# Attention and expert layer: product with v two steps behind its scores, side jobs a step later, and expert rows sent as two bf16 planes that DMA transposes in pairs

## The chip, the core and the metric

The kernel runs on one core of a Trainium2 chip. TensorE (PE, its weight loads shown as PEld) multiplies, ScalarE (ACT), VectorE (DVE) and GpSimd (POOL) work on rows and on TensorE's results, and SyncE (SP) issues most of the DMA transfers. Each engine goes through its own list of instructions in order, and engines wait for one another by semaphores. The metric is the device time of one execution in microseconds (us), the median of several runs.

## What is computed

Eight sequences of 1024 tokens with 128 features go through an attention layer and then through a layer of eight experts, of which each token uses one. The reference, cut to that:

```python
def _L0_attn_ref(x, norm_g, Wq, Wkv, Wout, out_norm_g):
    xn = layer_norm(x, norm_g)
    q = xn @ Wq                                   # 8 heads of 64
    k, v = (xn @ Wkv)[..., :dh], (xn @ Wkv)[..., dh:]   # one head
    ...
    q, k = l2norm(q * SCALE) * rs, l2norm(k) * rs
    attn = softmax(jnp.einsum('bhid,bjd->bhij', q, k), axis=-1)
    out = jnp.einsum('bhij,bjd->bhid', attn, v)
    ...
    return layer_norm(out @ Wout, out_norm_g)

def _L0_ffn_ref(x, router_w, expert_fc, expert_proj):
    probs = softmax(jnp.einsum('btd,ed->bte', x, router_w), axis=-1)
    mask = one_hot(jnp.argmax(probs, axis=-1), E)
    h = jnp.square(jax.nn.relu(jnp.einsum('btd,edh->ebth', x, expert_fc)))
    return jnp.einsum('ebtd,bte->btd', jnp.einsum('ebth,edh->ebtd', h, expert_proj), mask)

h = _layernorm(x) * (1 + ca) + sa
x = x + ga * _L0_attn_ref(h, ...)
h = _layernorm(x) * (1 + cb) + sb
x = x + gb * _L0_ffn_ref(h, ...)
```

The inputs are float32, x is 8 x 1024 x 128, the experts' hidden size is 512. Products that need more than bf16 are split: a float32 value is the sum of a high bf16 part (its upper half) and a low one.

## The kernel before

**Tiles and macros.** The 64 tiles of 128 tokens (NT = 64, eight to a sequence b) are swept by `macro(b, par, m)`, one per tile number M = 8b + m, with eight steps s = 0 to 7 in each. Every engine has its own `macro` and runs the same sweep, so the order on each engine is written out by hand. Steps are counted through as X = 8M + s. A step handles 256 keys of one head for 512 queries.

**The attention chain.** TensorE writes the scores of step X + 2 into one of two halves of `ps_s` (`scores`, LOOK = 2, four products at L1202). ScalarE takes their exponential into a ring of four tiles `probs` (L664). VectorE subtracts the upper halves and leaves the low part `rest` (L1065). TensorE multiplies both parts with v into `ps_o` (L1394 for the high part, L1397 for the low one, sixteen products a step). The product with v of step X - 1 stands behind the scores of step X + 2. After each four steps a head is done: ScalarE copies `ps_o` to `o_raw` (L717), which must be over before the next product with v may write there (`s_ocp`); GpSimd sums (L506) and scales (L512) it.

**Side jobs.** Other tiles' work stands between, on TensorE ahead of the scores of its step: in s = 0 the projection to q, k and v for tile M + 8 (`project`, L1212 and L1214), in s = 1 the output projection for tile M - 5 (L1318) and the transpose of the second normed row `h2` of tile M - 6 (L1327), in s = 3 the router's product (L1330) and, when m % 4 = 2, the ranks of four tiles (L1335 to L1341), in s = 5 the transposes of the attention output (L1362), in s = 6 the transpose of the first normed row (L1208). VectorE and ScalarE have theirs at given steps too: the copy of `o_raw` at s = 1 and 5, the reciprocals (L1073) after them, statistics at s = 2 and 6, the q, k rows at s = 3 to 5. In the first sequence (b = 0) the experts' weights are also prepared, among it the low parts of `fc_sb` on GpSimd (L561).

**Rows to experts.** Each token's row `pay` (h2, x, gate, token number; 388 floats) is scattered by GpSimd to `routed_rows` in DRAM at a place given by its expert (`send_rows`). The last seven macros (M = 64 to 70) have no attention left and carry three blocks of experts' rows each (`tail_turns`), blocks 0 to 18; blocks 19 to 70 run in a plain loop behind them.

**An expert block.** SyncE reads the block's address from `row_tab` into a register (L415) and loads 128 rows (L416, `load`, six blocks ahead, into a ring of eight). TensorE transposes h2 (`turn_rows`, L1262, three blocks ahead, into `ps_o`), ScalarE copies it (`copy_hT`, L690), VectorE makes the low part (`split_hT`, L1034). TensorE's `up` (L1274, L1276, two blocks ahead) has sixteen products, ScalarE does relu (L695) and square (L700), TensorE's `down` (L1286) four float32 products, VectorE gates and adds (L1044, L1047, `finish`) and GpSimd scatters the result (L486). A load of block j waits until block j - 8 is finished (`f_yf`). Every four blocks TensorE reads four offsets of the weights into registers (`load_offsets`).

## Time and profile before

| | us |
|---|---|
| median of 3 runs (lowest, highest) | 1338.16 (1337.02, 1338.62) |
| profiled execution, its own time | 1336.39 |
| its span, first to last instruction | 1334.7 |
| TensorE busy | 1279.7 (96%) |
| VectorE busy | 1163.3 (87%) |
| ScalarE busy | 907.0 (68%) |
| GpSimd busy | 781.1 (59%) |
| granted TensorE clock, mean of the span | 0.985 |

The sweep's first macro begins some 50 us into the span, attention ends near 1161 us, the plain loop of experts' blocks begins near 1205 us. Busy time on TensorE counts overlapping products once, each with an end that the profile models, so a short wait of that engine is better read from the distance between the starts of two products than from its idle time. Starts of the two passes of a float32 product are counted apart, so four such products are shown as x8.

### The profile page before, as it was taken

The page shows a single profiled execution, that of the slowest core. Times are in us where ns is not written, and L with a number is a line of the kernel's source. Part 1 is how long each engine was busy: PE and PEld are TensorE (multiplying, and loading weights), DVE is VectorE, ACT ScalarE, POOL GpSimd, SP SyncE. Part 2 cuts the span into 40 slices and gives each one's busy share as a digit, 9 for nine tenths or more (in the row PEclk, how much of TensorE's full clock was granted, in tenths as well). Part 3 has the DMA queues.
Part 4 walks back from the last instruction along what each step waited for, and adds up shares of the span by engine and source line. Part 5 has one row for each costly group of instructions (what it writes and reads, how often), then busy time and mean ns, then how long its engine had stood idle before and what let it go on. Part 6 is the DMA issues. An engine that isn't in the chain of part 4 may idle for free.

```text
span 1334.7 us, 38118 instructions
## 1 busy us (share of the span) xinstructions
PE 1279.7 (96%) x13420; PEld 968.8 (73%) x13420; DVE 1163.3 (87%) x2656; ACT 907.0 (68%) x1572; POOL 781.1 (59%) x663
## 2 busy tenths in 40 slices
PE   5699999999999999999999999999999999999997
PEld 2366777777777777777777777777777777788996
DVE  6789999999999999999999999999999889765443
ACT  4566777777767777767777777777676666556664
POOL 4534555756666666666575757575657464655444
PEclk8699999999999999999999999999999999999998
DMA  2422221212221122211121212121212011145542
GB/s 66 92 66 57 49 62 35 54 32 48 48 49 45 45 51 49 45 41 46 39 52 31 57 43 57 33 57 39 57 31 51 17 34 45 39 128 147 167 125 64
DMA packets 137754, 76.55 MB, mean 57 GB/s; under 512 B 93625, under 2 KB 131150, under 8 KB 137568
## 3 DMA queue, kind: packets, MB, share of 16 engines
q1 hardware_dynamic: 130944, 56.99, 19.3%
q0 software_dynamic: 6624, 17.12, 3.7%
q8 instruction: 112, 1.84, 0.6%
q14 instruction: 74, 0.61, 0.2%
HBM read 34.37 MB, written 19.18 MB: 40 GB/s over the span
## 4 chain that ended last, share of the span: by engine, by line
PE 60%; DVE 21%; issue 11%; POOL 4%; ACT 2%; DMA 0%; DVEq 0%; POOLq 0%; SPq 0%; ACTq 0%
PE ps_s L1202 20%; PE ps_o L1394 11%; PE ps_o L1397 10%; DVE rest L1065 8%; PE ps_s L1286 5%; PE ps_m L1212 3%; PE ps_m L1318 3%; PE ps_s L1274 3%; DVE qs L831 2%; POOL rq L501 2%; PE ps_s L1276 2%; DVE qn L813 1%; DVE ss L804 1%; PE ps_m L1362 1%; DVE st L766 1%
## 5 line engine op out<-in xcount | busy, mean ns | idle before, releaser
L664 ACT ACTIVATE probs<-ps_s 128x1024 f32<-128x1024 f32 x512 | 523.9, 1023 | 223.0 <-PE ps_s L1202 222.4
L1065 DVE TENSOR_TENSOR rest<-probs 128x1024 bf16<-128x1024 f32 x512 | 639.6, 1252 | 1.8 <-ACT probs L664 0.9
L1202 PE MATMUL ps_s<-q_T,k_T 128*128 128x512 f16 x2048 | 527.7, 380 | 6.9 <-issue 6.9
L1394 PE MATMUL ps_o<-v_hl,probs 128*128 128x129 bf16 x4096 | 520.9, 220 | 10.2 <-DVE rest L1065 6.5
L1397 PE MATMUL ps_o<-v_hl,rest 128*128 128x129 bf16 x4096 | 520.4, 220 | 0.0
L1394 PEld LDWEIGHTS ps_o<-v_hl,probs 128*128 128x128 bf16 x4096 | 398.9, 98 | 91.2 <-DVE rest L1065 28.2
L1397 PEld LDWEIGHTS ps_o<-v_hl,rest 128*128 128x128 bf16 x4096 | 401.1, 98 | 50.7 <-issue 0.3
L506 POOL TENSOR_TENSOR o_sum<-o_raw 128x256 f32<-128x256 f32 x128 | 141.2, 1103 | 261.8 <-ACT o_raw L717 261.2
L1202 PEld LDWEIGHTS ps_s<-q_T,k_T 128*128 128x128 f16 x2048 | 192.4, 100 | 132.9 <-issue 10.0
L501 POOL TENSOR_TENSOR rq<-zz,power 128x10 f32<-128x10 f32 x64 | 176.1, 2752 | 48.7 <-DVE zz L806 48.7
L486 POOL DMA_INDIRECT routed_rows<-pay,dest_i x64 | 99.5, 1555 | 55.6 <-issue 55.3
L556 POOL TENSOR_TENSOR rs<-zz,power 128x1 f32<-128x1 f32 x64 | 77.4, 1210 | 83.9 <-DVE zz L774 82.7
L512 POOL TENSOR_TENSOR o_all<-o_sum,o_rin 128x256 f32<-128x256 f32 x128 | 114.4, 893 | 5.7
L486 POOL DMA_INDIRECT out_dram<-qkv,tok_i x71 | 70.1, 987 | 71.2 <-DVE qkv L1047 64.4
L497 POOL TENSOR_TENSOR rs<-ve,power 128x2 f32<-128x2 f32 (+1 forms) x78 | 85.6, 1097 | 19.4 <-DVE ve L774 19.2
L1286 PE MATMUL ps_s<-pj_T,probs 128*128 x568 | 79.7, 284 | 0.1
L1274 PE MATMUL ps_s<-hT,fc_sb 128*128 128x128 bf16 x568 | 75.0, 223 | 3.8 <-DVE hT_lo L1034 2.9
L1212 PE MATMUL ps_m<-wq_sb,hT_a 128*128 128x512 f32 x128 | 74.9, 668 | 3.9 <-ACT hT_a L623 3.9
L717 ACT COPY o_raw<-ps_o 128x516 f32<-128x516 f32 x128 | 74.5, 582 | 2.7 <-PE ps_o L1397 2.7
L630 ACT COPY qkv<-ps_m 128x512 f32<-128x512 f32 x64 | 37.4, 584 | 57.0 <-PE ps_m L1212 57.0
L1276 PE MATMUL ps_s<-hT_lo,fc_sb 128*128 128x128 bf16 x568 | 74.6, 217 | 0.0
L813 DVE TENSOR_TENSOR qn<-qkv,rq 128x576 f32<-128x576 f32 x64 | 70.6, 1103 | 1.7 <-POOL rq L501 1.6
(180 smaller groups left out, 1578.0 us busy)
## 6 DMA issues: line engine op xcount, KB each, us to landing
q_T<-routed_rows SPq DMA_DIRECT2D x71, 194.0 KB, 2.5
x_in<-in_L_attn_x_dram SPq DMA_DIRECT2D x64, 64.0 KB, 2.4
x_res<-in_L_attn_x_dram SPq DMA_DIRECT2D x64, 64.0 KB
pay<-mod_rows SPq DMA_DIRECT2D x64, 64.0 KB, 3.3
pj_in<-n_L_ffn_expert_proj_dram SPq DMA_DIRECT2D x8, 256.0 KB, 3.9
fc_sb<-in_L_ffn_expert_fc_dram SPq DMA_DIRECT2D x8, 256.0 KB, 4.1
routed_rows<-filler SPq DMA_DIRECT2D x8, 194.0 KB, 3.8
rows_f<-mod_rows SPq DMA_DIRECT2D x8, 192.0 KB, 3.7
```

The costliest lines, as they stand in the source:

```text
L486: return g.indirect_dma_start(dst, bass.IndirectOffsetOnAxis(ap=idx, axis=0), src, None, **bounds)
L501: g.tensor_tensor(rq[:], zz[:, 0:NQK + 1], power[:, 0:NQK + 1], ALU.pow).then_inc(s_rq, 1)
L506: g.tensor_tensor(o_sum[:], o_raw[:, um, :, 0:DH], o_raw[:, um, :, DH:2 * DH], ALU.add).then_inc(s_osum, 1)
L512: g.tensor_tensor(o_all[:, uh, :, hh * DH:(hh + 1) * DH], o_sum[:], o_rin[:, um, :].rearrange("p (t o) -> p t o", o=1).broadcast_to([P, HT ...
L664: a.activation(probs[:, k % RING, :], ps_s[:, k % 2, :, :].rearrange("p k n -> p (k n)"), ACT.Exp).then_inc(s_exp, 1)
L1065: v.tensor_tensor(rest[:, s % RING, :], pr, top(pr), ALU.subtract).then_inc(s_rest, 1)
L1202: last = te.matmul(ps_s[:, s2 % 2, jc, :], k_T[:, kp, part, ch * P:(ch + 1) * P], q_T[:, kp, half, h, :], start=(part == 0), stop=(part == 1))
L1212: te.matmul(ps_m0[:, 0:INNER], hT_a[:], wq_sb[:], start=True, stop=True).then_inc(s_jq, 1)
L1274: te.matmul(ps_s[:, 0, j % 2, c4 * P:(c4 + 1) * P], wc, top(hT[:, j % 2, :]), start=(n == 0), stop=False)
L1286: last = te.matmul(ps_s[:, 1, j % 2, 0:D], act2[:, j % 2, c4 * P:(c4 + 1) * P], wd[:, c4 * D:(c4 + 1) * D], start=(c4 == 0), stop=(c4 == H ...
L1394: te.matmul(o, top(probs[:, s1 % RING, :])[:, cols_], vv, start=(jj == 0 and jc == 0 and it % 2 == 0), stop=False, skip_group_check=True)
L1397: last = te.matmul(o, rest[:, s1 % RING, cols_], vv, start=False, stop=(jj == 3 and jc == 1), skip_group_check=True)
```

## The change

Two edits are made together.

**Attention sweep.** A new constant TRAIL = 2: the product with v of step X - 2 now stands in step X, and ahead of the scores of step X + 2. The transpose of h2, its copy on ScalarE, and the transpose of h1 with its copy each move a step later (s = 1 to 2, s = 6 to 7). VectorE's reciprocals move from s = 1 and 5 to s = 2 and 6. On ScalarE the squares of q and k now stand ahead of the exponential in s = 0, and `copy_hTa` ahead of it in s = 7.

**Rows as planes.** h2 goes to a tile of its own (`h2_f`). ScalarE writes its bf16 rounding into the first half of the row's h2 part in `pay`, GpSimd the difference `h2_f` minus that, as bf16, into the second half (one instruction each per tile, and `send_rows` waits for it). For an expert block SyncE issues two loads, one for the planes (`b_pl`) and one for the rest of the row (`b_in`), reads addresses four at a time (`load_bases`), and for every two blocks a DMA transpose of the four planes into `hT` (`turn_pair`, four blocks ahead, ring of three pairs). `turn_rows`, `copy_hT` and `split_hT` are gone, and `up` waits for the transposed pair.

```diff
--- before.py
+++ after.py
@@ -17,9 +17,11 @@
...
 RING = 4
+TRAIL = 2
 BR = 8
 UP_AHEAD = 2
-T_AHEAD = 3
+T_AHEAD = 4
+T_RING = 3
 LD_AHEAD = 6
...
@@ -408,12 +415,35 @@
...
 
+            bases = {}
+
+            def load_bases(j):
+
+                regs = nc.values_load_multi_w_load_instructions(
+                    row_tab[0:1, j:j + 4], engines=[mybir.EngineType.SP], min_val=0, max_val=E * CAP,
+                    skip_runtime_bounds_check_because="the table is clamped to the last region when it is written")[1]
+                for k in range(4):
+                    bases[j + k] = regs[k]
+
             def load(j):
...
                 k = j % BR
+                if j % 4 == 0:
+                    load_bases(j)
                 wait(sp, f_yf, j + 1 - BR)
-                base = sp.value_load(row_tab[0:1, j:j + 1], min_val=0, max_val=E * CAP)
-                sp.dma_start(b_in[:, k, :], rows_dram[bass.ds(base, P), :]).then_inc(f_ld[k], 16)
+                sp.dma_start(b_pl[:, k, :], rows_dram[bass.ds(bases[j], P), 0:D]).then_inc(f_lp[k], 16)
+                sp.dma_start(b_in[:, k, :], rows_dram[bass.ds(bases[j], P), D:W]).then_inc(f_ld[k], 16)
+
+            def turn_pair(j):
+
+                if j % 2:
+                    return
+                k, r = j % BR, (j // 2) % T_RING
+                for n in range(min(2, NBLK - j)):
+                    wait(sp, f_lp[k + n], 16 * (j // BR + 1))
+                sp.wait_ge(f_F, j - 2 * T_RING + 2) if j >= 2 * T_RING else None
+                sp.dma_start_transpose(hT[:, r, :, :], b_pl[:, k:k + 2, :].bitcast(BF16).rearrange("p k d -> p (k d)")
+                                       ).then_inc(f_T[r], 16)
 
...
@@ -489,6 +521,7 @@
...
                 pool.wait_ge(s_tok, q + 1).then_inc(s_go, 1)
+                pool.wait_ge(s_plo, q + 1).then_inc(s_go, 1)
                 pool.wait_ge(s_gt[k], 16 * b).then_inc(s_go, 1)
...
@@ -537,6 +570,11 @@
...
                     rsqrt_1(M + 9, both)
+                if known(M - 6, 0, NT):
+                    k2 = (m - 6) % PR
+                    wait(pool, s_phi, M - 5)
+                    rows = pay[:, k2, 0:D].bitcast(BF16)
+                    g.tensor_tensor(rows[:, D:2 * D], h2_f[:], rows[:, 0:D], ALU.subtract).then_inc(s_plo, 1)
                 finish_at(M, 2)
...
@@ -716,10 +748,11 @@
...
                                    ps_o[:, :, 0:2 * VC]).then_inc(s_ocp, 1)
-                    if s == 1 and known(r2, 0, NT):
+                    if s == 2 and known(r2, 0, NT):
                         wait(act, s_jh, r2 + 1)
...
                         a.copy(h2T[:], ps_m1[:, 0:P]).then_inc(s_h2T, 1)
+                        a.copy(pay[:, (m - 6) % PR, 0:D].bitcast(BF16)[:, 0:D], h2_f[:]).then_inc(s_phi, 1)
                     if s == 2 and known(r1, 0, NT):
...
@@ -743,12 +776,11 @@
...
                         copy_qkv(t, m % 2)
+                        square_qk(t, m % 2)
+                    if s == 7 and known(ta, 0, NT):
+                        copy_hTa(ta)
                     if known(X + LOOK, 0, NT * NS):
                         exp_scores(X, (s + LOOK) % NS)
-                    if s == 6 and known(ta, 0, NT):
-                        copy_hTa(ta)
-                    if s == 0 and known(t, 0, NT):
-                        square_qk(t, m % 2)
                     for j in tail_turns(M, s):
...
@@ -1028,26 +1060,20 @@
...
 
-            def split_hT(j):
-                wait(dve, f_hT, j + 1)
-                wait(dve, f_F, j - 1)
-                v.tensor_tensor(hT_lo[:, j % 2, :], hT[:, j % 2, :], top(hT[:, j % 2, :]), ALU.subtract
-                                ).then_inc(f_hL, 1)
-
             def finish(j):
...
                 wait(dve, f_ld[k], 16 * (j // BR + 1))
-                v.tensor_copy(tok_i[:, j % 4, :], b_in[:, k, TOK:TOK + 1])
+                v.tensor_copy(tok_i[:, j % 4, :], b_in[:, k, TOK - D:TOK - D + 1])
                 wait(dve, f_D, j + 1)
-                v.tensor_tensor(y_g[:, j % 2, :], ps_s[:, 1, j % 2, 0:D], b_in[:, k, 2 * D:3 * D], ALU.mult
+                v.tensor_tensor(y_g[:, j % 2, :], ps_s[:, 1, j % 2, 0:D], b_in[:, k, D:2 * D], ALU.mult
                                 ).then_inc(f_yg, 1)
                 wait(dve, f_yg, j + 1)
-                v.tensor_tensor(y_fin[:, j % 4, :], y_g[:, j % 2, :], b_in[:, k, D:2 * D], ALU.add).then_inc(f_yf, 1)
+                v.tensor_tensor(y_fin[:, j % 4, :], y_g[:, j % 2, :], b_in[:, k, 0:D], ALU.add).then_inc(f_yf, 1)
 
             def expert_turn(j):
-                stages(j, (split_hT, T_AHEAD), (finish, 0))
+                stages(j, (finish, 0))
 
...
@@ -1064,10 +1090,10 @@
...
 
-                    if s in (1, 5):
-                        U = 2 * M - 1 if s == 1 else 2 * M
-                        if known(M - (s == 1), 0, NT):
-                            um = 1 if s == 1 else 0
+                    if s in (2, 6):
+                        U = 2 * M - 1 if s == 2 else 2 * M
+                        if known(M - (s == 2), 0, NT):
+                            um = 1 if s == 2 else 0
                             wait(dve, s_ocp, U + 1)
...
@@ -1076,7 +1102,9 @@
...
                             wait(dve, s_r3, r2 + 1)
-                            v.scalar_tensor_tensor(out=pay[:, k2, 0:D], in0=t_f[:], scalar=rs_3[:, 0:1],
+                            wait(dve, s_jh, r2)
+                            wait(dve, s_plo, r2)
+                            v.scalar_tensor_tensor(out=h2_f[:], in0=t_f[:], scalar=rs_3[:, 0:1],
                                                    in1=rows_f[:, p2, 1, :], op0=ALU.mult, op1=ALU.add).then_inc(s_h2, 1)
...
@@ -1252,28 +1280,20 @@
...
 
-            def turn_rows(j):
-
-                k = j % BR
-                if j == 0:
-                    pe.wait_ge(s_ocp, 2 * NT)
-                wait(pe, f_ld[k], 16 * (j // BR + 1))
-                wait(pe, f_hT, j - 1)
-                te.transpose(ps_o[:, j % 2, 0:P], b_in[:, k, 0:D], ident[:]).then_inc(f_T, 1)
-
             def up(j):
...
                     pe.wait_ge(s_wlo, E)
-                wait(pe, f_hL, j + 1)
+                r = (j // 2) % T_RING
+                wait(pe, f_T[r], 16 * (j // 2 // T_RING + 1))
                 wait(pe, f_rl, j - 1)
...
                         wc = we[:, c4 * P:(c4 + 1) * P, 1 - n]
-                        te.matmul(ps_s[:, 0, j % 2, c4 * P:(c4 + 1) * P], wc, top(hT[:, j % 2, :]),
+                        te.matmul(ps_s[:, 0, j % 2, c4 * P:(c4 + 1) * P], wc, hT[:, r, 2 * (j % 2), :],
                                   start=(n == 0), stop=False)
-                        last = te.matmul(ps_s[:, 0, j % 2, c4 * P:(c4 + 1) * P], wc, hT_lo[:, j % 2, :],
+                        last = te.matmul(ps_s[:, 0, j % 2, c4 * P:(c4 + 1) * P], wc, hT[:, r, 2 * (j % 2) + 1, :],
                                          start=False, stop=(n == 1))
...
@@ -1318,13 +1337,13 @@
...
                         last.then_inc(s_jy, 1)
-                    if s == 1 and known(r2, 0, NT):
+                    if s == 2 and known(r2, 0, NT):
                         if isinstance(b, int):
...
                         wait(pe, s_h2, r2 + 1)
-                        te.transpose(ps_m1[:, 0:P], pay[:, (m - 6) % PR, 0:D], ident[:]).then_inc(s_jh, 1)
+                        te.transpose(ps_m1[:, 0:P], h2_f[:], ident[:]).then_inc(s_jh, 1)
                     if s == 3 and known(r2, 0, NT):
...
@@ -1372,19 +1391,16 @@
...
 
-                    if known(X + LOOK, 0, NT * NS):
-                        scores(b, par, m, s)
-
-                    if known(X - 1, 0, NT * NS):
-                        s1 = (s - 1) % NS
-                        m1 = (m - (s == 0)) % TB
+                    if known(X - TRAIL, 0, NT * NS):
+                        s1 = (s - TRAIL) % NS
+                        m1 = (m - (s < TRAIL)) % TB
                         jj = s1 % 4
-                        vp = par if m or s else 1 - par
+                        vp = par if m or s >= TRAIL else 1 - par
                         if m1 == 0 and s1 < 4:
...
                             wait(pe, s_ocp, 2 * M + s1 // 4)
-                        wait(pe, s_rest, X)
+                        wait(pe, s_rest, X - TRAIL + 1)
                         for jc in range(2):
...
@@ -1397,6 +1413,9 @@
...
                         last.then_inc(s_pv, 1)
+
+                    if known(X + LOOK, 0, NT * NS):
+                        scores(b, par, m, s)
 
...
```

**TensorE, one macro of the sweep with m % 4 = 3** (ps_m are side jobs, ps_s the scores, ps_o the product with v, of which the sixteen rows are cut to their first two). Before:

```order
L1202 MATMUL ps_s<-q_T,k_T 128x512 x4
L1394 MATMUL ps_o<-v_hl,probs 128x129
L1397 MATMUL ps_o<-v_hl,rest 128x129
...
L1318 MATMUL ps_m<-wout_sb,oT 128x128 x4
L1327 MATMUL ps_m<-ident,pay 128x128
L1202 MATMUL ps_s<-q_T,k_T 128x512 x4
L1394 MATMUL ps_o<-v_hl,probs 128x129
L1397 MATMUL ps_o<-v_hl,rest 128x129
...
```

and now:

```order
L1230 MATMUL ps_s<-q_T,k_T 128x512 x4
L1337 MATMUL ps_m<-wout_sb,oT 128x128 x4
L1413 MATMUL ps_o<-v_hl,probs 128x129
L1416 MATMUL ps_o<-v_hl,rest 128x129
...
L1230 MATMUL ps_s<-q_T,k_T 128x512 x4
L1346 MATMUL ps_m<-ident,h_f 128x128
L1413 MATMUL ps_o<-v_hl,probs 128x129
L1416 MATMUL ps_o<-v_hl,rest 128x129
...
```

Scores and products with v alternate as before; a side job that stood between a product with v and the next scores now stands between scores and a product with v.

**ScalarE, steps 7, 0, 1 and 2 of the sweep.** Before:

```order
L664 ACTIVATE probs<-ps_s 128x1024
L630 COPY qkv<-ps_m 128x512
L632 COPY qkv<-ps_m 128x128
L664 ACTIVATE probs<-ps_s 128x1024
L639 ACTIVATE sq<-qkv 128x576
L717 COPY o_raw<-ps_o 128x516
L722 COPY h2T<-ps_m 128x128
L664 ACTIVATE probs<-ps_s 128x1024
L726 COPY y_o<-ps_m 128x128
L664 ACTIVATE probs<-ps_s 128x1024
```

and now:

```order
L702 ACTIVATE probs<-ps_s 128x1024
L668 COPY qkv<-ps_m 128x512
L670 COPY qkv<-ps_m 128x128
L677 ACTIVATE sq<-qkv 128x576
L702 ACTIVATE probs<-ps_s 128x1024
L749 COPY o_raw<-ps_o 128x516
L702 ACTIVATE probs<-ps_s 128x1024
L754 COPY h2T<-ps_m 128x128
L755 CAST pay<-h_f 128x128
L759 COPY y_o<-ps_m 128x128
L702 ACTIVATE probs<-ps_s 128x1024
```

The squares no longer stand between an exponential and the copy of o_raw; the new cast to `pay` stands ahead of the copy of y_o.

**SyncE, the plain loop of experts' blocks** (the expert buffers are views of q_T, so their names read q_T). Before, one block and the next:

```order
L415 TENSOR_LOAD row_tab
L415 ISA x2
L416 ISA
L416 DMA q_T<-routed_rows 128x388
```

and now, two blocks:

```order
L422 TENSOR_LOAD row_tab
L434 ISA
L434 DMA q_T<-routed_rows 128x128
L435 ISA
L435 DMA q_T<-routed_rows 128x260
L445 DMA_TRANSPOSE q_T<-q_T 128x4x128
L434 ISA
L434 DMA q_T<-routed_rows 128x128
L435 ISA
L435 DMA q_T<-routed_rows 128x260
```

The table is read once for four blocks, each block has two loads, and a transpose stands between the loads of an even block and those of the next.

## Rows read from the trace of the kernel before

**Rows 1.** Windows: us, busy by engine (instructions), clock, DMA share, GB/s.
```profile
190.00:1030.00 840.00, 834.84 (x8765) 618.91 (x8763) 803.27 (x1723) 604.70 (x1017) 529.09 (x388) 1.00 0.20 45
1158.00:1170.00 12.00, 8.31 (x111) 7.26 (x109) 5.66 (x20) 4.92 (x15) 4.38 (x6) 1.00 0.07 22
```
**Rows 2.** Waits, 200 to 1100 us: who for whom, us, times, longest.
```profile
PEld ps_o L1394 <- DVE rest L1065: 23.4, 50, 1.5
```
**Rows 3.** Timeline, TensorE, starts of `project`: start, us, what, count.
```profile
563.15 1.08 PE L1212 MATMUL ps_m<-wq_sb,hT_a 128*128 128x512 f32 x2
...
580.26 1.08 PE L1212 MATMUL ps_m<-wq_sb,hT_a 128*128 128x512 f32 x2
...
598.29 1.08 PE L1212 MATMUL ps_m<-wq_sb,hT_a 128*128 128x512 f32 x2
```
**Rows 4.** Timeline, TensorE, steps 6 and 7 of M = 30 (m % 4 = 2).
```profile
594.46 0.59 PE L1202 MATMUL ps_s<-q_T,k_T 128*128 128x512 f16 x2
595.17 0.23 PE L1394 MATMUL ps_o<-v_hl,probs 128*128 128x129 bf16 x1
...
596.09 1.03 PE L1202 MATMUL ps_s<-q_T,k_T 128*128 128x512 f16 x4
597.37 0.23 PE L1394 MATMUL ps_o<-v_hl,probs 128*128 128x129 bf16 x1 [0.25 <-DVE rest L1065]
```
**Rows 5.** Timeline, VectorE and GpSimd, steps 5 to 7 of M = 30.
```profile
593.89 1.22 DVE L1065 TENSOR_TENSOR rest<-probs 128x1024 bf16<-128x1024 f32 x1
...
598.16 0.74 POOL L506 TENSOR_TENSOR o_sum<-o_raw 128x256 f32<-128x256 f32 x1
...
598.21 1.78 DVE L1065 TENSOR_TENSOR rest<-probs 128x1024 bf16<-128x1024 f32 x1
```
**Rows 6.** Timeline, the copy of o_raw: M = 1, then M = 32.
```profile
80.89 0.23 PE L1394 MATMUL ps_o<-v_hl,probs 128*128 128x129 bf16 x1 [0.39 <-ACT o_raw L717]
...
626.63 0.22 PE L1397 MATMUL ps_o<-v_hl,rest 128*128 128x129 bf16 x1
...
626.90 0.58 ACT L717 COPY o_raw<-ps_o 128x516 f32<-128x516 f32 x1
```
**Rows 7.** Timeline, steps 6 and 7 of M = 1.
```profile
90.87 2.06 DVE L1065 TENSOR_TENSOR rest<-probs 128x1024 bf16<-128x1024 f32 x1
...
92.98 0.23 PE L1394 MATMUL ps_o<-v_hl,probs 128*128 128x129 bf16 x1 [0.28 <-DVE rest L1065]
```
**Rows 8.** Timeline, first blocks at the end of attention.
```profile
1162.50 0.91 DVE L1034 TENSOR_TENSOR hT_lo<-hT 128x128 bf16<-128x128 f32 x2 [0.72 <-ACT hT L690]
...
1164.72 0.60 ACT L695 ACTIVATE probs<-ps_s 128x512 f32<-128x512 f32 x1 [2.09 <-PE ps_s L1276]
```
**Rows 9.** Timeline, TensorE in M = 67.
```profile
1188.33 0.30 PE L1327 MATMUL ps_m<-ident,pay 128*128 128x128 f32 x1 [0.28 <-DVE pay L1079]
```
**Rows 10.** Timeline, TensorE, blocks of the plain loop.
```profile
1280.41 0.27 PE L1262 MATMUL ps_o<-ident,q_T 128*128 128x128 f32 x1
...
1282.37 0.27 PE L1262 MATMUL ps_o<-ident,q_T 128*128 128x128 f32 x1
...
1294.95 0.27 PE L1262 MATMUL ps_o<-ident,q_T 128*128 128x128 f32 x1
...
1295.06 0.22 PE L1274 MATMUL ps_s<-hT,fc_sb 128*128 128x128 bf16 x1
```
**Rows 11.** Source lines, SyncE: issue ns min/median/max and landing; loads, then transposes.
```profile
L416 SPq DMA_DIRECT2D q_T<-routed_rows x71: 332/333/448, 1124.4 to 1313.1; - x71
...
DMA to landing us min/median/max: 2.3/2.5/4.5
...
L395 SPq DMA_TRANSPOSE q_T<-qs x64: 1231/1238/2499, 22.8 to 1031.3; - x64
...
DMA to landing us min/median/max: 3.0/3.1/5.6
```
**Rows 12.** DMA issues: count, median us to landing.
```profile
k_T<-qs SPq DMA_TRANSPOSE x64, 2.4
```

35 lines of the change are left out of this document (18 added, 17 removed).

## The prediction

> **What bounds the kernel now.** I first read the busy shares, then the slices, then the waits by total, and last the timelines at the waits. The page gives TensorE 96% of the span, and in the stretch from 190 to 1030 us it is busy 834.84 of 840 us at the full clock [rows 1]. So only three things can shorten the time: fewer products on TensorE, fewer waits of TensorE, and the few places where the order makes it stand. VectorE is next, 803.27 of the same 840 us, which leaves it about 0.75 us in each of the 49 macros. The waits say who holds TensorE up in the sweep: the low part `rest` [rows 2]. The timeline says where. An ordinary macro lasts 580.26 - 563.15 = 17.11 us, one with m % 4 = 2 lasts 598.29 - 580.26 = 18.03 us [rows 3]. There VectorE has the ranks and choices of four tiles to do besides, and is late with two tiles `rest`. Scores start (1.03 - 0.38) / 3 = 0.22 us apart (0.38 is the modelled length of one), so the product with v was due at 594.89 and came at 595.17 (0.28 late), and was due at 596.96 and came at 597.37 (0.41 late) [rows 4]. The remaining 0.23 us are the rank products themselves. This pattern is there in 12 macros, M = 10, 14 and so on to 54.
>
> **Edit 1, the sweep.** The number of products is the same, and by the order scores and products with v alternate as before. What changes is what stands ahead of which product, and so how late a releaser may be.
> - Macros with m % 4 = 2: the product with v of step 8M + 6 now has the projection ahead of it, whose first product alone takes 1.08 us [rows 3]. That covers 0.41 us: 12 x 0.41 = 4.9 us gained. The product of step 8M + 5 has the transpose of h1 ahead of it in either order, nothing new; its 0.28 us may stay or go (0 to 3.4 us). I take 5 us, ends 2 and 8.
> - First sequence: in M = 0 to 4 the low weights on GpSimd stretch one `rest` to 2.06 us, and the product behind it comes late by 0.28 us of idle time as shown, 0.44 us by the starts [rows 7]. It is again the one that gets the projection ahead of it: 5 x 0.44 = 2.2 us. In M = 1 to 4 the product of s = 1 waits for the copy of o_raw, 0.39 us of idle time shown, 0.56 us by the starts [rows 6], since the squares stand between. They are now ahead of the exponential: 4 x 0.56 = 2.2 us.
> - What gets tighter: the copy of o_raw. It starts 0.27 us after the start of the last product with v and takes 0.58 us [rows 6], 0.85 us with what releases TensorE still to add. Sixteen products with v take 596.09 - 595.17 = 0.92 us [rows 4], 0.06 each. Ahead of the next product with v stood the scores (0.06 + 4 x 0.22 = 0.94 us) and in s = 5 also four transposes; now in s = 6 the scores alone, in s = 2 the scores and one transpose. With ScalarE free nothing is lost; with ScalarE late by more than 0.1 us it is lost one for one, twice a macro at most. ScalarE is busy 604.70 of 840 us [rows 1] and has the casts of q and k ahead of that exponential, so the copy can come late in s = 5; the transposes that now stand ahead of the product with v give some of that back. I take 1 us lost in all, ends 0 and 6.
> - The other moved side jobs keep a distance of a whole step, about 1.8 us (0.92 for the product with v, 0.88 for the scores), between a product, its copy and the next product on it. New work: a cast of one 128 x 128 tile on ScalarE and a subtraction on GpSimd for each tile, both beside TensorE, and VectorE as busy as before.
>
> Sum for the sweep: 5 + 2.2 + 2.2 - 1 = 8.4 us, ends 2 and 14.
>
> **The port, a row and a rule.** In the same macro a `rest` takes 1.78 us in place of 1.22, and GpSimd's sum of 256 elements (0.74 us) had begun 0.05 us ahead of it [rows 5]: VectorE lost 0.56 us. The new subtraction has half the elements, so by that row I estimate 0.4 us. It follows an `rs` of GpSimd and so falls anywhere in VectorE's row of work. The Trainium skill states in "SBUF — State Buffer", section "SBUF: two separate sides", that a VectorE operation with two SBUF inputs and a GpSimd operation share a port pair under an exclusive lock, the one that starts first keeping it for the whole instruction. Row and rule agree here; by the rule the cost would be a whole subtraction of VectorE's time in each macro, by the sum above nothing, since 0.75 us a macro are free. It is the second rival below.
>
> **Edit 2, the junction.** From 1158 to 1170 us TensorE is busy 8.31 of 12 us [rows 1]: it waits for the last `rest`, then for the copies and splits of the first blocks, VectorE 0.72 us on a copy, ScalarE 2.09 us on the first `up` [rows 8]. Copies and splits are gone, the planes are transposed long before, and the output projection now stands ahead of the last product with v, beside the wait. New there: the copy of h2T on ScalarE comes behind relu (0.60 us [rows 8]) and square of block 0, which is about as long, and the router's product waits for it, about 1.5 us. Of 3.7 us I take 2.5 as gained, ends 1 and 4.
>
> **Edit 2, the experts' blocks.** A transpose costs TensorE 1295.06 - 1294.95 = 0.11 us and an ordinary block 1282.37 - 1280.41 = 1.96 us [rows 10]; without it 1.85.
> - Blocks 19 to 70: 52 x 0.11 = 5.7 us, and about 1 us of waits for splits goes.
> - Macros 65 to 70: 18 x 0.11 = 2.0 us, and about 1.2 us of such waits. There GpSimd holds TensorE up too (in M = 67 h2 came late, 0.28 us idle as shown [rows 9]), behind scatters of rows; the subtraction stands in the same queue and TensorE comes sooner: 0.7 us lost. Net 2.5 us.
> - SyncE: four blocks now need eight loads at 0.33 us plus some 0.07 for registers, and two transposes at 1.24 [rows 11], with a table read (1 us at most, an estimate) about 6.7 us, against 4 x 1.85 = 7.4. It fits, with little to spare.
> - Is the transpose there in time? Call the finish of block j - 2 zero. The loads of j + 6 go out (0.8 us); the planes of j + 5, sent one block before, land 2.5 us after their issue [rows 11], at about 0.7; the transpose lands 2.4 us (256 columns) to 3.1 us (1024 columns) after its issue [rows 11, 12], for 512 columns say 2.8: ready at 3.7. `up` of j + 4 starts three blocks after the end of `down` of j - 2, which was some 0.8 us before zero (an estimate: two small VectorE operations and their releases): at 3 x 1.85 - 0.8 = 4.75. About 1 us to spare. While the eight filler blocks are written, loads take up to 4.5 us [rows 11]. Then the planes are there at 2.7, the transpose (say 4) at 6.7, and a block lasts (6.7 + 0.8) / 3 = 2.5 us: 8 x 0.65 = 5 us at worst; I take 3.5 us lost, ends 0 and 6.
>
> Sum for the tail: 2.5 + 2.5 + 5.7 + 1 - 3.5 = 8.2 us, ends 1 and 14.
>
> **The sum.** 8.4 + 8.2 = 16.6 us off the profiled execution's own time of 1336.39 (span 1334.7 and 1.7 around it), which is 1.8 under the median: 1338.16 - 16.6 = 1321.6, rounded 1321.
>
> **Rivals.**
> 1. *The transposes pace the tail, slower.* With the slowest landings of the rows, 4.5 us for a load and 5.6 for a transpose [rows 11], in every pair, planes are there at 2.7, the pair at 8.3, and a block lasts (8.3 + 0.8) / 3 = 3.0 us, 52 x 1.04 = 54 us lost. Half of that excess (2.5 us a block) gives 52 x 0.5 - 13 = 13 us slower, about 1351. It decides from about 2.2 us a block on, where the other gains of some 13 us are used up. For it: a scatter by GpSimd runs in every block, and slow transposes were seen. Against: the medians leave 1 us.
> 2. *The subtraction holds VectorE up.* 0.4 us more in the macro that is late already, and less reserve in the three others: about 0.4 us in each of 16 groups, 6 us, so 1327, and with ScalarE late for the copy as well up to 1331.
> 3. *The tail gains nothing*: pairs land just late enough for 1.96 us a block, and the fill costs its 5 us: 1321 + 6 = 1327 to 1333.
> 4. *More than forecast*: also the 0.28 us goes and the fill costs nothing: 1321 - 3.4 - 3.5 - 1 = 1313, down to 1308.
>
> **How the numbers follow.** Forecast (1314 to 1326) 0.53; rival 1 0.12; rival 2 0.15; rival 3 0.13; rival 4 0.07. The range 1309 to 1334 holds the forecast and rivals 2 to 4 but for their ends, a little over 0.8. A measurement here can tell 0.2% (2.7 us) from no change. Slower than that: rival 1 except where it only eats the gain, 0.10. Within it: where rivals 1, 2 and 3 come together, 0.06. Faster: 0.84.
>
> **What would show it.** In the profile after, macros with m % 4 = 2 near 17.5 us and the others at 17.1; the wait PEld ps_o on `rest` much shorter; in M = 1 to 4 the product after the copy of o_raw on time; blocks of 1.85 us with `up` waiting for no DMA; transposes landing under 3.5 us. Wrong would be: new waits of TensorE for the copy of o_raw, `rest` tiles of 1.6 us or more in each macro, or `up` waiting for the transposed pair outside the filler blocks.

## The result, and the profile after

The changed kernel takes 1330.69 us (median of 5 runs, 1330.57 to 1332.92) beside 1337.21 us (1336.07 to 1338.62) for the kernel before: ratio 0.9955, 95% interval 0.9941 to 0.9970. It is faster by 6.5 us, where 16.6 were forecast. The two profiled executions, with spans of 1334.7 us before and 1328.9 after, show where the difference arose. The windows of the profile after, against [rows 1]. The second row is the junction, which came some 12 us earlier; 1158 to 1170 us, the third row, is now a stretch of blocks. The fourth is a stretch of the tail, for all 74.00 us of which TensorE was busy before:

```profile
190.00:1030.00 840.00, 831.48 (x8813) 628.24 (x8812) 812.72 (x1731) 621.28 (x1065) 568.10 (x438) 1.00 0.21 46
1146.30:1158.30 12.00, 10.53 (x136) 9.53 (x134) 5.54 (x21) 6.08 (x17) 4.44 (x7) 1.00 0.30 48
1158.00:1170.00 12.00, 11.99 (x140) 11.16 (x139) 8.00 (x40) 7.23 (x16) 7.66 (x10) 1.00 0.60 144
1246.00:1320.00 74.00, 70.95 (x835) 65.00 (x833) 23.75 (x110) 42.42 (x69) 34.77 (x36) 1.00 0.59 140
```

TensorE now waits in the tail, and the end of the sweep is earlier. The starts of `project` answer to [rows 3]: an ordinary macro (571.45 - 554.51) lasts 16.94 us, one with m % 4 = 2 now 17.91 (17.6 in most groups), and the next one, m % 4 = 3, 17.60, where it lasted about as long as an ordinary one before. (Means of macros below are taken from the start of the scores of step 0 in one macro to that in the next, which moves less with the new order: 17.66 and 17.53 us for these two.)

```profile
554.51 1.02 PE L1240 MATMUL ps_m<-wq_sb,hT_a 128*128 128x512 f32 x2
...
571.45 1.02 PE L1240 MATMUL ps_m<-wq_sb,hT_a 128*128 128x512 f32 x2
...
589.36 1.02 PE L1240 MATMUL ps_m<-wq_sb,hT_a 128*128 128x512 f32 x2
...
606.96 1.02 PE L1240 MATMUL ps_m<-wq_sb,hT_a 128*128 128x512 f32 x2
```

The waits of the stretch 200 to 1100 us (who for whom, us, times, longest) against [rows 2]: the wait for `rest` fell from 23.4 to 8.3 us, the copy of o_raw is waited for 53 times, and a wait of the transposes of the normed output (L1381) is there.

```profile
PEld ps_o L1410 <- ACT o_raw L749: 19.1, 53, 0.7
PEld ps_m L1381 <- POOL o_all L545: 10.4, 13, 0.9
...
PEld ps_o L1410 <- DVE rest L1091: 8.3, 13, 1.0
```

These totals count weight loads that run ahead of the products. By the starts of the products the copy of o_raw costs nothing in ordinary macros (0.86 us from the scores to the product with v, as without it) and about 0.1 us in those with m % 4 = 2 and 3; the wait of L1381 costs 0.54 us in M = 31. The timeline of M = 31 shows who really came last for L1381. The name in its row, `o_all`, had ended at 600.37; TensorE started only when the copy `lg` (L767) was under way. That copy stood on ScalarE behind an exponential, and this one behind the scaling of v (`v_hl`), which had waited 1.58 us for GpSimd's power `rq` of 2.88 us. `rq` in turn was released by VectorE's `zz`: VectorE enters this macro late from the ranks and choices of the one before.

```profile
596.65 2.88 POOL L534 TENSOR_TENSOR rq<-zz,power 128x10 f32<-128x10 f32 x1 [0.41 <-DVE zz L838]
599.51 0.86 POOL L545 TENSOR_TENSOR o_all<-o_sum,o_rin 128x256 f32<-128x256 f32 x1
599.56 0.35 ACT L685 ACTIVATE v_hl<-qkv,rq 128x64 bf16<-128x64 f32 x1 [1.58 <-POOL rq L534]
599.82 1.00 ACT L702 ACTIVATE probs<-ps_s 128x1024 f32<-128x1024 f32 x1
600.33 1.21 POOL L530 TENSOR_TENSOR rs<-ve,power 128x2 f32<-128x2 f32 x1
600.72 0.16 ACT L767 COPY lg<-ps_m 128x8 f32<-128x8 f32 x1
...
600.98 0.63 PE L1381 MATMUL ps_m<-ident,o_all 128*128 128x128 f32 x4 [0.38 <-issue]
```

Now the tail. The waits from 1150 to 1325 us have a line that the kernel before could not have, TensorE's `up` for the transposed pair:

```profile
PE ps_s L1294 <- DMA q_T<-q_T: 9.9, 10, 2.4
```

A piece of SyncE's queue (L434 loads the planes, L435 the rest of a row, L445 transposes a pair; start, duration of the issue) shows a queue with hardly a gap, and among its load issues one of 1.92 us where 0.33 is usual:

```profile
1248.05 1.79 SPq L445 DMA_TRANSPOSE q_T<-q_T  x1
...
1269.94 0.34 SPq L435 DMA_DIRECT2D q_T<-routed_rows  x1
1270.41 1.22 SPq L445 DMA_TRANSPOSE q_T<-q_T  x1
1271.83 0.41 SPq L434 DMA_DIRECT2D q_T<-routed_rows  x1
1272.42 0.33 SPq L435 DMA_DIRECT2D q_T<-routed_rows  x1
1272.94 1.92 SPq L434 DMA_DIRECT2D q_T<-routed_rows  x1
1275.05 0.33 SPq L435 DMA_DIRECT2D q_T<-routed_rows  x1
1275.65 1.19 SPq L445 DMA_TRANSPOSE q_T<-q_T  x1
...
1299.32 1.19 SPq L445 DMA_TRANSPOSE q_T<-q_T  x1
```

From the transposing DMA at 1248.05 to the one at 1299.32 there are twelve pairs: 4.27 us a pair, 2.14 a block, and the blocks take 2.12. Beside the filler writes it is worst. There the queue stood from the end of a transposing issue at 1213.88 to the first filler write at 1216.77, and TensorE had a wait of 2.4 us, after which its clock stood at the lower level, 1.2 GHz (0.5 in the records), from 1229.1 to 1232.5 us. The tail has another such stretch, 1184.7 to 1188.1 us, behind a wait of 1.49 us for the second normed row and one of 0.48:

```profile
1183.24 0.30 PE L1346 MATMUL ps_m<-ident,h_f 128*128 128x128 f32 x1 [1.49 <-DVE h_f L1107]
...
1229.11 0.29 PE L1294 MATMUL ps_s<-q_T,fc_sb 128*128 128x128 bf16 x1 [2.42 <-DMA q_T<-q_T]
```

For the comparisons below I took the start of the first product of each `up` from the timelines. Mean time of a block in us, by stretches of blocks, with the start of the first `up` and the span:

```
kernel        first up  0-5   5-19  19-24 24-35 35-45 45-70  span
before        1163.5    2.59  2.76  2.14  2.16  2.09  2.04   1334.7
changed       1149.4    2.47  2.79  2.24  2.74  2.03  2.12   1328.9
e1_trail      1148.5    2.96  2.77  2.11  2.15  2.08  2.04   1321.4
e2_planes     1165.3    2.42  2.71  2.27  2.80  2.10  2.11   1344.4
ld_act        1155.1    2.50  2.77  2.41  2.78  2.20  2.22   1339.9
fill_act      1149.4    2.49  2.78  2.27  2.33  2.46  2.11   1328.4
ring_loads    1152.7    2.42  2.98  2.21  2.56  2.06  2.01   1329.9
ring_pairs    1151.8    2.61  2.96  2.19  2.00  2.32  2.08   1327.9
ring_act      1151.2    2.56  3.07  2.12  1.99  2.10  2.11   1326.6
gap_sp        1153.0    2.42  3.01  2.21  2.47  2.11  2.02   1330.4
gap_act       1152.0    2.59  2.98  2.12  2.03  2.11  2.00   1324.1
gap_sp4       1151.1    2.47  2.80  1.96  2.67  1.95  2.10   1327.2
gap_act4      1150.7    2.47  2.81  1.98  2.26  1.92  1.93   1317.9
```

(In the profiled execution of `e1_trail` the clock was at the lower level from 1150.1 to 1156.9 us, where its slow first blocks are.) The lead over the kernel before is 14.1 us at the first `up`, and 5.8 at the end: the sweep and the junction brought more than forecast, and the tail, which was to bring some more, gave 8.3 back.

### The profile page after: what moved, and what is told of

Same layout as the page of the kernel before. It is cut to its first block, busy times and chain, and to the rows that moved or that the text cites. A ratio compares the mean times of both kernels' runs of the same rounds, so it can differ in the third digit from the quotient of the medians.

```text
span 1328.9 us, 37971 instructions
## 1 busy us (share of the span) xinstructions
PE 1265.6 (95%) x13349; PEld 972.1 (73%) x13349; DVE 1143.7 (86%) x2585; ACT 916.7 (69%) x1565; POOL 823.6 (62%) x727
## 4 chain that ended last, share of the span: by engine, by line
PE 54%; DVE 18%; issue 13%; POOL 6%; SPq 4%; DMA 3%; ACT 1%; DVEq 0%; POOLq 0%; ACTq 0%
PE ps_s L1230 20%; PE ps_o L1410 11%; PE ps_o L1413 11%; DVE rest L1091 7%; PE ps_m L1337 3%; PE ps_m L1240 3%; PE ps_s L1306 2%; DVE qn L845 2%; POOL routed_rows L518 2%; DVE ss L836 1%; DMA q_T<-q_T 1%; SPq L445 1%; POOL o_all L545 1%; PE ps_m L1381 1%; POOL rs L594 1%
## 5 line engine op out<-in xcount | busy, mean ns | idle before, releaser
L1091 DVE TENSOR_TENSOR rest<-probs 128x1024 bf16<-128x1024 f32 x512 | 627.1, 1228 | 4.0 <-ACT probs L702 3.3
L539 POOL TENSOR_TENSOR o_sum<-o_raw 128x256 f32<-128x256 f32 x128 | 146.9, 1147 | 240.9 <-ACT o_raw L749 240.2
L1230 PEld LDWEIGHTS ps_s<-q_T,k_T 128*128 128x128 f16 x2048 | 180.0, 98 | 130.1 <-issue 10.1
L545 POOL TENSOR_TENSOR o_all<-o_sum,o_rin 128x256 f32<-128x256 f32 x128 | 105.0, 820 | 70.6 <-DVE o_rin L1099 39.0
L518 POOL DMA_INDIRECT routed_rows<-pay,dest_i x64 | 89.7, 1401 | 43.4 <-issue 43.4
L1070 DVE TENSOR_TENSOR sq<-ps_s,q_T 128x128 f32<-128x128 f32 x71 | 20.6, 291 | 86.1 <-PE ps_s L1306 85.2
L1294 PE MATMUL ps_s<-q_T,fc_sb 128*128 128x128 bf16 x568 | 75.5, 224 | 10.4 <-DMA q_T<-q_T 9.9
L1240 PE MATMUL ps_m<-wq_sb,hT_a 128*128 128x512 f32 x128 | 71.8, 645 | 3.9 <-ACT hT_a L661 3.9
L1296 PE MATMUL ps_s<-q_T,fc_sb 128*128 128x128 bf16 x568 | 75.4, 221 | 0.0
L1306 PEld LDWEIGHTS ps_s<-pj_T,probs 128*128 128x128 f32 x568 | 70.5, 195 | 4.4 <-issue 2.9
```

The lines of the kernel that those rows point to most:

```text
L518: return g.indirect_dma_start(dst, bass.IndirectOffsetOnAxis(ap=idx, axis=0), src, None, **bounds)
L539: g.tensor_tensor(o_sum[:], o_raw[:, um, :, 0:DH], o_raw[:, um, :, DH:2 * DH], ALU.add).then_inc(s_osum, 1)
L545: g.tensor_tensor(o_all[:, uh, :, hh * DH:(hh + 1) * DH], o_sum[:], o_rin[:, um, :].rearrange("p (t o) -> p t o", o=1).broadcast_to([P, HT ...
L1091: v.tensor_tensor(rest[:, s % RING, :], pr, top(pr), ALU.subtract).then_inc(s_rest, 1)
L1230: last = te.matmul(ps_s[:, s2 % 2, jc, :], k_T[:, kp, part, ch * P:(ch + 1) * P], q_T[:, kp, half, h, :], start=(part == 0), stop=(part == 1))
L1240: te.matmul(ps_m0[:, 0:INNER], hT_a[:], wq_sb[:], start=True, stop=True).then_inc(s_jq, 1)
```

## The experiments

**Each half alone.** `e1_trail` is the kernel before with the first half of the change, `e2_planes` the changed kernel with the first half undone:

```diff
-                    if known(X - 1, 0, NT * NS):
+                    if known(X - TRAIL, 0, NT * NS):
...
-                        wait(pe, s_rest, X)
+                        wait(pe, s_rest, X - TRAIL + 1)
```

> First half of the change alone: the product with v trails by two steps and the side jobs stand a step later; expert rows stay whole fp32 rows that TensorE transposes, as before. My theory (the sweep gained what it shows, the tail lost it): the lead of 14.1 us that the changed kernel has at its first `up` is kept, since the tail is that of before at 2.04 to 2.17 us per block: 1323 us, 1321 to 1325. Rival (a tail that starts earlier gains less, because what it waits for at its start does not come earlier): most of the lead is gone by block 20, 1328 to 1332 us. Rival (the planes are what made the ordinary macro 0.17 us shorter): macros stay at 17.11 us and the time is 1327 us or more.

Measured: 1322.03 us, ratio 0.9882 (0.9868 to 0.9896), beside 1337.18. As expected: the lead is kept through the tail. It is also larger than in the changed kernel at the first `up`, as macros with m % 4 = 2 last 17.32 us on average instead of 17.66.

> Second half alone: rows as two bf16 planes, transposed by DMA in pairs, with the order of the sweep as before. My theory: the sweep stands as before within 1 us, the tail loses 7 to 9 us: 1345 us, 1341 to 1348, with the blocks of the filler writes at 2.6 to 2.8 us each and the last 25 at 2.12. Rival (GpSimd's new subtraction of 0.9 us per macro disturbs VectorE in the sweep unless the product with v has its second step of slack): 0.2 us or more per macro on top, 1355 us or more. Rival (the tail loses only because it starts earlier): about 1337 us.

Measured: 1347.58 us, 1.0084 (1.0071 to 1.0097). So the first half brings 15.2 us, the second costs 10.4, and together they would make 4.8; 6.5 was measured. Each half has its effect alone, and the loss is not one of starting earlier. One part of the expectation missed: the sweep did not stand within 1 us, macros 8 to 55 took 837.0 us instead of 833.7, with ordinary macros of 17.2 us.

**Who paces the tail: SyncE's issues?** `ld_act` moves the loads of the rest of the rows to ScalarE's queue, `fill_act` the filler writes:

```diff
-                sp.dma_start(b_in[:, k, :], rows_dram[bass.ds(bases[j], P), D:W]).then_inc(f_ld[k], 16)
+                act.dma_start(b_in[:, k, :], rows_dram[bass.ds(act_bases[j], P), D:W]).then_inc(f_ld[k], 16)
```

> The changed kernel with one move: the load of the rest of each expert row is issued from ScalarE's queue and no longer from SyncE's; the bytes, the transposing DMAs and their number stay. Theory 1 (SyncE's queue is full: four loads and a transposing DMA per pair take 4.27 us from one transposing to the next, as against 4.08 us of TensorE's work): the last 25 blocks go at 2.04 to 2.06 us instead of 2.12, the blocks beside the filler writes at 2.2 to 2.4 instead of 2.74, and the time is 1322 to 1326 us. Theory 2 (the transposing DMAs' own transfers or their landing set the pace): blocks stay at 2.12 and 2.74 us, 1329 to 1333 us. If ScalarE is the one that lacks the time for the issues, slower than 1331 us.

Measured: 1338.90 us, 1.0004 (0.9994 to 1.0013), the blocks slower still. TensorE waits for the transposed pair as before (1235 to 1325 us):

```profile
PE ps_s L1324 <- DMA q_T<-q_T: 10.7, 8, 3.0
```

SyncE's queue had idle time in this run, 1.2 us ahead of each transposing DMA on average (its waits from 1246 to 1300 us are shown further down). The first `up` also came 5.7 us later, as I take it because ScalarE stood for the first loads at the end of the sweep, so the total says little on the tail. Why the late blocks are slower too (2.22 us) is open.

> The changed kernel with the eight filler writes (and the register load and wait ahead of them) issued from ScalarE's queue instead of SyncE's. Theory 1 (SyncE's issue time): blocks 24 to 35 go at 2.2 to 2.3 us instead of 2.74, 1325 us (1323 to 1327), and the last 25 blocks are unchanged at 2.12. Theory 2 (the filler writes cost through their transfers, which hold back the landings): no change, 1329 to 1333 us.

Measured: 1330.88 us, 0.9955 (0.9938 to 0.9972). The filler blocks went from 2.74 to 2.33 us, as theory 1 has it, and blocks 35 to 45 from 2.03 to 2.46: what was saved was waited for a little later. Issue time counts there, but something else holds the pace.

**Deeper rings.** `ring_loads` and `ring_pairs` have twelve row buffers:

```diff
-BR = 8
+BR = 12
...
-LD_AHEAD = 6
+LD_AHEAD = 8
```

> The changed kernel with row buffers for 12 blocks instead of 8 and the loads 8 blocks ahead instead of 6; the transposing DMAs stay 4 blocks ahead with three buffers. The loads then no longer wait for the addition that closes block j-2, so SyncE's queue is free of that wait. Theory A (SyncE's own time for its instructions is full): the pace of the last 25 blocks stays 2.12 us and the total within 2 us of 1331. Theory B (a loop of latencies: addition of block j-2, loads on the queue, transposing DMA and its landing of 2.6 to 4.6 us, `up`, `down`, addition of block j+4; 12.8 us for six blocks): the loop is opened, the last 25 blocks go at 2.04 to 2.06, the filler blocks at 2.4 to 2.6, total 1324 to 1328 us.

Measured: 1331.67 us, 0.9954 (0.9938 to 0.9971).

> As the run with 12 row buffers and loads 8 ahead, and the transposing DMAs 6 blocks ahead of their turn instead of 4, with five buffers for transposed pairs. Theory A (SyncE's issue time): still 2.12 us for the last 25 blocks, 2.6 or more beside the filler writes, 1329 us or more. Theory B (latency): two more blocks, 4 us, of slack for each landing; last 25 blocks at 2.04, blocks 24 to 35 at 2.15 to 2.35, no half-clock stretch inside the tail, total 1319 to 1324 us. Neither touches the sweep: the first `up` stays at 1149 to 1150 us.

Measured: 1330.54 us, 0.9950 (0.9934 to 0.9967). In both the late blocks were faster at first sight (2.01, 2.08), blocks 5 to 19 slower (2.98, 2.96), and the total did not move. I took that for a sign that depth does not matter; a side effect, found later, was in it. From the `up` of block 19 to that of block 70 the two took 110.1 and 108.2 us where the changed kernel took 114.7, a gain of 4.6 and 6.5 us. It was lost ahead of that stretch: the first `up` came 3.3 and 2.4 us later, and blocks 0 to 19 took 2.4 and 3.0 us more.

> The changed kernel with 12 row buffers, loads 8 and transposing DMAs 6 blocks ahead (from the first tail turn on), and from block 28 on the load of the rest of a row issued from ScalarE's queue. Theory 1 (two limits: SyncE's own time of 4.14 us per pair, which the deeper rings leave, and the loop of latencies, which the move to ScalarE alone leaves): with both lifted SyncE needs some 3 us per pair, so the last 25 blocks go at TensorE's own pace of 1.85 to 1.95 us and the waits for a transposed pair vanish there; total 1318 to 1323 us. Theory 2 (the transfers themselves, planes, transposes and scatters on the same DMA engines, are full): still 2.08 to 2.2 us per block, 1329 us or more.

Measured: 1329.58 us, 0.9947 (0.9931 to 0.9962), last blocks 2.11, with the side effect still in it. Theory 1 in that form fell: SyncE had idle time, 1.2 us ahead of each transposing DMA. What the queue waited for gave the next theory. In every kernel so far but `ring_loads`, the transposing DMA of a pair (T_AHEAD + 1 for its second block) waits for a plane load that was issued one turn before (LD_AHEAD), on the same queue. So plane load, landing, transposing issue and next plane load follow each other, however deep the rings are. `ring_loads`, with 8 and 4, had three turns between them already.

**The loop opened.** `gap_sp` loads 8 blocks ahead from turn 19 on and still transposes 4 ahead, so in the plain loop it is `ring_loads` again; `gap_act` has ScalarE issue the rest of the rows as well, from block 28.

```diff
-                stages(j, (load, LD_AHEAD), (turn_pair, T_AHEAD))
+                stages(j, (load, LD_LATE), (turn_pair, T_AHEAD))
```

> The changed kernel with 12 row buffers; up to tail turn 18 everything is issued as in it, from turn 19 on the loads run 8 blocks ahead instead of 6, while the transposing DMAs stay 4 ahead with three buffers. A pair's second plane is then loaded three turns before the transposing DMA that waits for it, no longer one. Theory C (a serial loop on SyncE's queue: plane load, its landing of 2.3 to 3.7 us for which the queue stands, transposing DMA of 1.2 to 2.4 us, next plane load, some 4.2 us per pair, whatever the depth of the rings): last 25 blocks at 2.01 to 2.04 us as in the run with early loads, where SyncE's own 4.1 us per pair takes over, blocks 24 to 35 at 2.5, total 1325 to 1328 us. Theory A alone (issue time): as the changed kernel, 2.1 us and 1330 us.

Measured: 1333.15 us, 0.9970 (0.9958 to 0.9982), outside both expectations; blocks 19 to 70 took 109.8 us, as in `ring_loads`.

> As the run before, and from block 28 on ScalarE's queue issues the load of the rest of each row. Theory C and A together (the loop opened by the loads two blocks further ahead, the issue time cut to about 3 us per pair by the move): the last 25 blocks at TensorE's own pace, 1.84 to 1.92 us, blocks 24 to 35 at 2.0 to 2.4, no waits of PE for a transposed pair behind block 40, total 1314 to 1320 us. If instead the DMA engines or the transposing transfers themselves are full (theory 2 of the earlier run): 2.08 or more per block, 1326 us or more.

Measured: 1326.06 us, 0.9919 (0.9905 to 0.9932), last blocks 2.00. Here the transposing DMA of block 56 went out at 1274.86 us and `up` came at 1283.39: no wait for it. The blocks take 1.84 us, but for those at j = 24, 30, 36, 42, 48, 54 and 60, which take 2.2 to 3.1, and the waits from 1235 us on name no DMA:

```profile
PEld ps_s L1321 <- issue: 4.9, 6, 1.3
PE ps_s L1321 <- issue: 3.8, 5, 1.1
```

Every sixth block is where TensorE loads the weight offsets of the next six: HALF_GROUP is half of BR, so twelve buffers had made groups of six out of groups of four in all seven runs with BR = 12. The last two runs put it back:

```diff
-            HALF_GROUP = BR // 2
+            HALF_GROUP = 4
```

> As the run with loads 8 ahead and part of them on ScalarE's queue, with one constant put back: twelve row buffers had also made TensorE's own loads of the experts' weight offsets come in groups of six (half of the buffers) instead of four. In that run TensorE's blocks took 1.84 us each but for two of every six, 2.5 to 3.1 and 2.2 us, exactly where those groups are loaded, and no wait for a transposed pair was left; the blocks under the sweep's end were slower too (2.98 us instead of 2.79), and the first `up` 2.6 us later. Theory: groups of four give 1.84 us with one block of 2.15 in four, 1.92 on average behind block 24, blocks 5 to 19 at 2.79, the first `up` at 1149.5; total 1314 to 1319 us, below the first half alone. Rival (those slow blocks are the loop with the transposing DMAs after all, which the group of six only hides): 1325 us or more.

Measured: 1319.69 us (1317.36 to 1320.33), 0.9854 (0.9821 to 0.9888), just above the 1319 expected, with block 28 still waiting 2.1 us for its pair behind the filler writes. It is below the changed kernel by 11 us; it cannot be told from `e1_trail`, whose interval it overlaps. From `gap_act` the constant alone brought 6.4 us.

> As the run with loads 8 ahead and all issues on SyncE's queue, with TensorE's offsets again in groups of four. This is the changed kernel with nothing but the loads two blocks further ahead in the plain loop. Theory C (serial loop on the queue, now open) with SyncE's own time of 4.1 us per pair as the next limit: last 25 blocks at 1.95 to 2.05 us, blocks 24 to 35 still at 2.4 to 2.6 beside the filler writes, total 1320 to 1326 us. If issue time alone were the cause: 2.12 us and 1330 us, as the changed kernel.

Measured: 1326.71 us, 0.9910 (0.9877 to 0.9943). Blocks 35 to 45 fell to 1.95 us. The total is 0.7 us above my range, blocks 24 to 35 went at 2.67 instead of 2.4 to 2.6, and the last 25 at 2.10, outside my 1.95 to 2.05: the queue fell behind and TensorE met it at block 56. From 1246.52 to 1302.47 there are thirteen pairs, 4.30 us each, with issues of 2.5 to 2.8 us among them:

```profile
1246.52 1.20 SPq L446 DMA_TRANSPOSE q_T<-q_T  x1
...
1270.66 2.72 SPq L446 DMA_TRANSPOSE q_T<-q_T  x1
...
1279.46 2.80 SPq L446 DMA_TRANSPOSE q_T<-q_T  x1
```

TensorE needs 1.92 x 2 = 3.84 us a pair. So loads two blocks further ahead, with the four more row buffers that they need, gave 4.0 us (1330.69 to 1326.71; the two intervals just touch), and the queue's relief then another 7.0 (to 1319.69). With groups of six the relief gave as much, 7.1 us (`gap_sp` to `gap_act`). Relief where the loads were not further ahead of the transposing DMA gave nothing in `ld_act`, and 1.0 us from `ring_pairs` to `ring_act`.

The queue's own waits for a landed plane load, from 1246 to 1300 us, tell which limit holds. The changed kernel, then `ld_act`, then `ring_act`:

```profile
SPq L444 <- DMA q_T<-routed_rows: 0.9, 3, 0.4
...
SPq L443 <- DMA q_T<-routed_rows: 14.5, 10, 2.7
...
SPq L446 <- DMA q_T<-routed_rows: 15.3, 12, 2.0
```

In the changed kernel the queue hardly waits, its own issues fill it. Where issues are taken off it, the time saved goes into the wait for the landing. In `gap_act4` it has no such wait in that stretch. So there are two limits of nearly the same height, and taking one away shows the other.

What is not settled is how much is due to the distance between load and transposing DMA and how much to depth as such. `ring_pairs` kept that distance at one turn, but had transposing DMAs 6 blocks ahead and five pair buffers, and its blocks 19 to 70 took 108.2 us, where `gap_sp4` took 111.2. It was not run with groups of four; by the 6.4 us that the constant brought in both other kernels I estimate 1324 us for it, below `gap_sp4`.

**The sweep's new waits.** Three places were tried. `e1_pow` puts GpSimd's power ahead of its sum, `e1_pow_sf` also the scores ahead of the product with v in steps 2 and 6, `e1_lgv` moves the scaling of v on ScalarE:

```diff
+                if known(t, 0, NT):
+                    rsqrt_qk(t)
                 if known(M - 1, 0, NT):
                     mm = (m - 1) % TB
                     sum_o(2 * M - 1, 1)
-                if known(t, 0, NT):
-                    rsqrt_qk(t)
```

> First half of the change alone, and GpSimd takes the power of the squared norms (for q, k and v of the tile to come) ahead of the sum of the two halves of the output instead of behind it. Theory (the new wait of 0.5 us in every fourth macro, the transposes of the normed output behind the copy of the router's logits, comes from that order on GpSimd): macros with m%4=3 fall from 17.6 to 17.1 us, 12 to 13 times, total 5 to 7 us below the first half alone: 1316 us. Rival (the wait comes from the copy of the raw output itself, a step later than before): within 1 us of 1322.

Measured: 1355.36 us, 1.0131 (1.0110 to 1.0151), 33 us slower than `e1_trail`. GpSimd's power now waits for VectorE's norms with the sum and all else behind it:

```profile
POOL rq L502 <- DVE zz L805: 175.4, 48, 5.7
```

> As the run before, and in the two steps of a macro that begin a new head pair's product with v (steps 2 and 6) the scores stand ahead of that product, which waits for the copy of the last product out of PSUM. Theory (PE waits 0.33 us for that copy, 53 times in the sweep, and a scores product of 0.9 us covers it): 12 to 17 us less, 1300 to 1305 us, if nothing else comes late. Rival (the exponential then decides: the scores come early only twice in eight steps and the product with v is as late as before for the rest of the chain): within 3 us of the run before. Slower if the weights' loads of that product then stand behind a product whose buffer waits for the exponential: above 1322.

Measured: 1354.58 us, 1.0129 (1.0112 to 1.0145). Beside the run before nothing; only the macros M = 1 and 2 went from 16.14 to 15.81 us, which is the 0.33 us of the copy. In later macros the product with v was not held by that copy: in `e1_trail` itself it starts in step 6 on average 0.86 or 0.87 us behind the start of the scores ahead of it (0.94 where m % 4 = 3), which is what four scores take. The copy's 17.5 us in the waits of that run were mostly weight loads ahead of their time.

> First half of the change alone, with ScalarE's scaling of v by its norm moved from ahead of the exponential of step 3 to behind the copy of the router's logits in step 4. Theory (the wait of 0.54 us in macros with m%4=3 comes from that scaling, which waits for GpSimd's power of up to 2.9 us and holds the exponential and the copy of the logits behind it): macros with m%4=3 fall from 17.47 to about 16.95 us, 12 times, total 6 us below the first half alone: 1315 to 1317 us. Rival (GpSimd's normed output itself is late in that macro): 1321 to 1323 us.

Measured: 1322.66 us, 0.9899 (0.9884 to 0.9914), as `e1_trail`, and m % 4 = 3 stays at 17.48 us. The transposes of the normed output came 11.08 us behind their macro's `project` in M = 31, 11.61 in `e1_trail`, so the copy `lg` had held them. They now start right behind the scores, with GpSimd's `o_all` over for 0.07 us only. But the 0.53 us were given back within the macro: the product with v at 602.32 waits 0.65 us, as ScalarE, now with v's scaling ahead of the casts of q and k, waits for VectorE:

```profile
598.54 0.86 POOL L513 TENSOR_TENSOR o_all<-o_sum,o_rin 128x256 f32<-128x256 f32 x1
...
599.47 0.60 PE L1361 MATMUL ps_m<-ident,o_all 128*128 128x128 f32 x4
600.05 0.30 ACT L657 CAST qs<-qn 128x128 f16<-128x128 f32 x1 [0.82 <-DVE qn L812]
```

One power of 2.88 us on GpSimd is ahead of all three, VectorE's `qn`, ScalarE's scaling and `o_all`, and it waits itself for VectorE's `zz`, as `e1_pow` showed.

The 0.34 us that the second half costs in macros with m % 4 = 2 (17.32 to 17.66) was looked for in GpSimd's subtraction:

```diff
-                    g.tensor_tensor(rows[:, D:2 * D], h2_f[:], rows[:, 0:D], ALU.subtract).then_inc(s_plo, 1)
...
+                        v.tensor_tensor(rows[:, D:2 * D], h2_f[:], rows[:, 0:D], ALU.subtract).then_inc(s_plo, 1)
```

> The changed kernel with the subtraction that makes the low plane of a row moved from GpSimd (0.9 us each) to VectorE, behind the copy of the high plane. Theory (GpSimd is late in the macros that also scatter rows, and `rest` is slowed while it runs): macros with m%4=2 fall from 17.66 to about 17.3 us as in the first half alone, 12 times, and the waits of 1.3 us for the transpose of h2 in the macros behind the sweep shrink; total 1324 to 1328 us. Rival (that cost comes from ScalarE's added copy of the high plane or the added wait of the scatter): no change, 1330 to 1332 us. Slower if VectorE's own order then delays the norms.

Measured: 1336.99 us, 0.9994 (0.9985 to 1.0003), with 17.89 us in those macros. VectorE now does the subtraction itself, 0.28 us each.

> The changed kernel with the three edits of the other runs of this call at once: deeper rings with ScalarE issuing part of the loads, the subtraction on VectorE, and ScalarE's scaling of v a step later. If the three are independent, as each theory has it: 10 us for the tail, 4 us and 6 us for the sweep off 1331, thus 1309 to 1314 us, below both kernels and below the first half alone. If the tail edits gain nothing: 1320 to 1325 us.

Measured: 1335.15 us, 0.9987 (0.9978 to 0.9996), far above both: the macros with m % 4 = 2 again at 17.89 us, the first `up` at 1156.3 and the groups of six in it.

> The changed kernel with GpSimd's subtraction for the low plane put behind the macro's scatters instead of ahead of them, where GpSimd waits for the copied output anyway. Theory (the subtraction delays GpSimd's scatters in macros with m%4=2 and 3, which then run beside VectorE's work): macros with m%4=2 fall from 17.66 to about 17.3 us, total 1326 to 1328 us. Rival (ScalarE's copy of the high plane costs it, not the subtraction): 17.66 stays, 1330 to 1332 us. Slower if the sum of the output halves behind it is then late: 1333 us or more.

Measured: 1337.59 us, 1.0004 (0.9991 to 1.0018): 17.66 us stays, and m % 4 = 3 grows from 17.53 to 17.82.

> The two runs before at once: loads further ahead and shared with ScalarE's queue in the tail, GpSimd's subtraction behind the scatters in the sweep. The two touch different stretches, so their gains should add: 1310 to 1317 us if both theories hold, below the first half alone at 1322 us.

Measured: 1332.41 us, 0.9963 (0.9950 to 0.9977). Neither another engine nor another place on GpSimd helps. The traces do show on what TensorE waits: in step 7 of these macros the product with v stands idle for `rest` for 0.26 us or more in all twelve of the changed kernel, and in three of twelve in `e1_trail`. VectorE is later, then; two of its operations that became longer are shown below. No run had the planes without the subtraction, so how much of the 0.34 us that makes is not shown. ScalarE's cast for the high plane and the new wait of the scatters were not tried.

## Why the prediction was wrong

The sum of the sweep was too small, and the sum of the tail had the wrong sign. That 1330.7 us lies in the range of 1309 to 1334 does not speak for the working: an error of 3 us on one side covered part of one of 14 us on the other.

- *m % 4 = 2: 5 us.* The size was right, 18.15 to 17.66 us on average (M = 8 to 55), 12 x 0.49 = 5.9. Of the two waits of [rows 4] one for `rest` is left, 0.26 us in nearly all of them; the copy of o_raw is waited for in M = 30 alone, 0.24 us.
- *m % 4 = 3: unchanged.* Wrong: 17.10 to 17.53 us, 12 x 0.43 = 5.1 us lost. VectorE has no less to do in the macro before and now enters this one later, its first `rest` 1.6 instead of 1.0 us behind the scores. What TensorE no longer waits for there it waits for here, by `zz`, `rq`, `v_hl`, an exponential and `lg`. The two macros together went from 35.25 to 35.19 us, so what was gained in one was lost in the next but for 0.8 us in all.
- *First sequence: 4.4 us.* 6.1 gained, from 147.1 to 140.9 us for macros 0 to 7; M = 1 to 3 last 16.14 us, with none of the waits of [rows 6, 7].
- *The copy of o_raw: 1 us lost.* A small wait, as said: about 0.1 us in one step of the macros with m % 4 = 2 and 3, which is in the numbers above.
- *Ordinary macros unchanged.* Wrong: 17.11 to 16.94, 24 x 0.17 = 4.2 us gained. Three side jobs take less time now that they stand ahead of a product with v (from start to start, M = 32): the projection to q 0.86 instead of 0.91 us, the output projection 0.89 instead of 0.95, the router's product 0.14 instead of 0.19. Why is open.
- These and some 0.7 us in the last eight macros make 11.8 us for the sweep, where 8.4 were forecast. The ends given there, 2 and 14, are not what the ends of its terms add up to (0.4 and 12.4).
- *Junction: 2.5 us.* Right: the first `up` is 14.1 us ahead, 2.3 more than the sweep gives. In the twelve microseconds of the junction TensorE is busy 10.53 us, where it was 8.31 [rows 1].
- *Macros 65 to 70: 2.5 us.* Nothing came: blocks 0 to 19 take 51.4 us after and 51.5 before. TensorE waited for the second normed row (L1346) four times, 4.0 us in all, 1.5 at most, and 3.4 us at the lower clock followed one of these waits; the kernel before was at the full clock there.
- *Blocks 19 to 70: 5.7 + 1.* The size was right and never reached TensorE: a block with no wait takes 1.84 us, as the forecast 1.85. But from block 19 to block 70 it took 114.7 us, before 106.3: 8.4 us lost.
- *Filler writes: 3.5 us lost.* Blocks 24 to 35 took 30.1 us instead of 23.7, 6.4 lost, and more against 1.85. The forecast priced slower landings there; `fill_act` (2.74 to 2.33 us a block) shows that the issues of the filler writes on SyncE's queue, which stand in no term, cost more than half of that, though the time came back in the ten blocks behind.

The step that failed is the time of SyncE's queue, "about 6.7 us" for four blocks, which "fits, with little to spare" in 7.4. It measured 8.5: twelve pairs from 1248.05 to 1299.32 us. Ten issues took 6.3 us instead of the 5.1 that the medians give: 0.33 and 1.24 were right as medians [rows 11], but six of the sixty issues took 1.36 to 2.08 us. No load issue had gone over 0.448 us before; a transposing one had reached 2.50 [rows 11], and the sum took the median. The time between the issues, table reads, registers and short waits, was 2.3 us instead of 1.6. What makes single issues long is open.

The chain "ready at 3.7, needed at 4.75" failed too. It took the plane load of one turn before as landed without cost to the queue; the waits of `ld_act` and `ring_act` show that the queue stands for it as soon as its issues leave room. And it took 2.8 us from the issue of a transposing DMA to its landing. Only for `ring_act` does the profile give that time for every pair, and its median is 1.0 us more, which is all that there was to spare (in the changed kernel the ten `up` that waited started 2.6 to 5.0 us behind the issue of their pair):

```profile
DMA to landing us min/median/max: 2.4/3.8/5.2
```

Rival 3 (the tail gains nothing, 1327 to 1333) is what the time came to, but the tail lost 8 us, by the mechanism of rival 1 in a smaller size, 2.25 us a block on average over blocks 19 to 70 instead of its 3.0. By my working rival 1 decides from 2.2 us a block on. It did not, for two reasons that have nothing to do with the queue: the sweep was 3.4 us better than the sum, and the blocks before took 2.08 us on average, not the 1.96 of [rows 10] from which I counted.

*The port.* Rival 2 happened in part. A `rest` was not slowed, from 200 to 1100 us it took 1219 ns on average with the subtraction and 1242 without it. Two small operations of VectorE were, `t_a` and `zz`; the changed kernel first, then `e1_trail`:

```profile
L823 DVE SCALAR_TENSOR_TENSOR t_a<-x_in,mv,rows_x 128x128 f32<-128x128 f32 x47 | 22.2, 471 | 0.3 <-issue 0.3
L838 DVE SCALAR_TENSOR_TENSOR zz<-clamp,zz,ss 128x9 f32<-128x9 f32 x47 | 21.6, 461 | 1.7
...
L791 DVE SCALAR_TENSOR_TENSOR t_a<-x_in,mv,rows_x 128x128 f32<-128x128 f32 x47 | 16.1, 343 | 0.0
L806 DVE SCALAR_TENSOR_TENSOR zz<-clamp,zz,ss 128x9 f32<-128x9 f32 x47 | 11.2, 238 | 1.7
```

That is 0.35 us a macro. 35 of the 47 `t_a` started while GpSimd did the subtraction and took 0.51 us, the others 0.35; 23 of the 47 `zz` started during GpSimd's `o_sum`, as VectorE came to them some 0.2 us later, and took 0.70, the others 0.23. GpSimd paid as well, with 0.9 us for a subtraction that I had at 0.4:

```profile
L577 POOL TENSOR_TENSOR pay<-h_f,pay 128x128 bf16<-128x128 f32 x53 | 48.3, 912 | 0.0
...
565.12 1.21 DVE L1091 TENSOR_TENSOR rest<-probs 128x1024 bf16<-128x1024 f32 x1
565.73 0.90 POOL L577 TENSOR_TENSOR pay<-h_f,pay 128x128 bf16<-128x128 f32 x1
566.26 0.51 DVE L823 SCALAR_TENSOR_TENSOR t_a<-x_in,mv,rows_x 128x128 f32<-128x128 f32 x1
```

Begun 0.6 us into a `rest`, it lasts 0.9 us; in `sub_late` the twelve that began ahead of a `rest` took 0.44. The exclusive lock of the Trainium skill ("SBUF — State Buffer", "SBUF: two separate sides") says that the one that starts first keeps the port pair for its whole instruction while the other waits. The trace agrees in that the later one is longer on either side, but a whole subtraction of VectorE's time in each macro, which the prediction drew from it, is not what this trace shows: `t_a` lost 0.16 us. In the macros with m % 4 = 2 the second half of the change costs 12 x 0.34 = 4.1 us, where rival 2 had 6.

## What to carry to other kernels

Cost a queue from start to start of its issues in a row, and with its long ones, not from the median length of one. Where it also has to wait for a load to land before its next instruction, count that landing as time of the queue, and put turns between the load and what needs it. Here this and the relief of the queue paid together; whether deeper rings alone would have done as much as the first was not settled. If two limits lie within a few per cent of each other, removing one shows little, so test them together. A wait removed from TensorE while VectorE has as much to do as before can come back in the next macro: read gains over a whole group of macros. And before changing a size in an experiment look for what else is computed from it: groups of six in place of four hid the gain of several runs here.

## What was not expected of the hardware

- DMA issues on SyncE take 0.33 us at the median, 1.2 for a transposing one, but the same lines reached 1.92, 1.58 (L435) and 2.40 us in the changed kernel; in the kernel before no load took over 0.45, while a transposing issue had reached 2.50.

```profile
L434 SPq DMA_DIRECT2D q_T<-routed_rows x71: 332/333/1922, 1113.0 to 1307.1; - x71
...
L445 SPq DMA_TRANSPOSE q_T<-q_T x36: 1188/1210/2403, 1119.9 to 1310.0; - x36
```

- Two waits of TensorE in the tail, of 2.4 us and of 1.5 and 0.5 us shortly after each other, were followed by 3.4 us at the lower clock (1.2 GHz) each; the kernel before had no such stretch in its tail. Such a wait can thus cost more than its length. It need not: in `gap_sp4` one of 2.66 us, ended at 1239.63 us, was followed by none.
- TensorE's loads of its weight offsets cost about 0.3 us in every fourth block in groups of four, but 0.3 to 1.3 us in one block and 0.3 us in the next in groups of six (`gap_act`, blocks of 2.2 to 3.1 us and then 2.2, against 1.84).
